# Decoder attention on one core: weighted values produced transposed, probabilities scaled before their transposes

## What was changed

The probabilities are divided by their row sums before they are transposed: the exponentials write the row sums too (`accum_out`), VectorE inverts them, and GpSimd multiplies. The product with the values is then formed transposed: the latent values are the weights, two heads' transposed probabilities the 256 columns, and two matmuls fill the lower and the upper 64 rows. The output transposes, the extra column of ones in `ckv` and the division after the product are gone. The engines' order within a step is new: queries, scores, the product of the step before, projection, then the transposes of the probabilities. The projection is spread over two steps of four, the absorptions get a bank of their own, the swapped halves are double-buffered and multiplied in place, and the wave parts in the last group start one step later.

```diff
-QUAD_PARTS = {6: (0,), 7: (1,), 8: (2,), 9: (3, 4), 10: (5,), 11: (6,), 12: (7, 8), 13: (9, 10), 14: (11,), 15: (12,)}
-BETWEEN = [(0, part) for part in range(13, PARTS)] + [(w, part) for w in range(1, WAVES) for part in range(PARTS)]
+QUAD_PARTS = {7: (0,), 8: (1,), 9: (2,), 10: (3, 4), 11: (5,), 12: (6,), 13: (7, 8), 14: (9, 10), 15: (11,)}
+BETWEEN = [(0, part) for part in range(12, PARTS)] + [(w, part) for w in range(1, WAVES) for part in range(PARTS)]
...
-MW_SLOTS = (6, 7, 8, 10)
-WO_SLOTS = (2, 3)
+MW_SLOTS = (6, 8, 10, 11)
+WO_SLOT = 2
+Y_SLOTS = (1, 2)
...
-        qs = sb(att, "qs", [128, CH])
-        qu = sb(att, "qu", [128, CH])
+        qs = sb(att, "qs", [128, 2, CH])
...
         nmax = sb(att, "nmax", [128, 2, HG])
+        rsum = sb(att, "rsum", [128, 2, HG])
+        pinv = sb(att, "pinv", [128, 2, HG])
         p = sb(att, "p", [128, 2, HG, S])
-        pT = sb(att, "pT", [128, HG, S])
-        rsum = sb(att, "rsum", [128, HG])
-        o = sb(att, "o", [128, HG, KVLR])
+        pT = sb(att, "pT", [128, 2, HG, S])
...
-        S_BANK, PT_BANK, PV_BANK, OT_BANK, Q_BANK, Y_BANK = 0, 2, 3, 4, 5, 6
-        WO_BANK, MW_BANK = Y_BANK, Y_BANK + 1
-        G_BANK, U_BANK, C_BANK, Z_BANK, W_BANK = 0, 2, 4, 5, 7
+        S_BANK, PT_BANK, PV_BANK, ABSORB_BANK, Q_BANK, Y_BANK = 0, 2, 3, 4, 5, 6
+        G_BANK, U_BANK, W_BANK, Z_BANK, C_BANK = 0, 2, 4, 5, 7
...
-            def times_sine(job):
+            def times_sine(job, par):
 
                 pool.wait_ge(qs_set, job + 1)
-                now(pool, q_set, job)
-                pool.tensor_tensor(by_b(qu[:, :]), by_b(qs[:, :]), over_b(rope[:, 1, :]), ALU.mult
-                                   ).then_inc(qu_set, 1)
+                part = by_b(qs[:, par, :])
+                pool.tensor_tensor(part, part, over_b(rope[:, 1, :]), ALU.mult).then_inc(qu_set, 1)
+
+            def scale_probs(n, m):
+
+                pool.wait_ge(pinv_set, n + 1)
+                pool.tensor_tensor(p[:, m % 2, :, :], p[:, m % 2, :, :],
+                                   pinv[:, m % 2, :].unsqueeze(2).to_broadcast([128, HG, S]), ALU.mult
+                                   ).then_inc(scaled, 1)
 
...
             def pool_group(gi, first, last):
                 for k in range(QUADS):
-                    if k + LEAD < QUADS or not last:
-                        times_sine(QUADS * gi + k + LEAD)
+                    m = k + LEAD - 1
+                    if m < QUADS or not last:
+                        times_sine(QUADS * gi + m, m % 2)
+                    scale_probs(QUADS * gi + k, k)
...
-                dve.tensor_tensor(part, part, qu[KVLR:, :], ALU.add).then_inc(q_set, 1)
+                dve.tensor_tensor(part, part, qs[KVLR:, m % 2, :], ALU.add).then_inc(q_set, 1)
 
...
-            def normalise(n):
-
-                pv = bank(PV_BANK)[:, 0:HG * (KVLR + 1)].rearrange("p (h c) -> p h c", h=HG)
-                dve.wait_ge(pv_done, n + 1)
-                dve.reciprocal(rsum[:, :], pv[:, :, KVLR]).then_inc(rsum_set, 1)
-                dve.wait_ge(rsum_set, n + 1)
-                now(dve, oT_done, n)
-                dve.tensor_tensor(o[:, :, :], pv[:, :, 0:KVLR],
-                                  rsum[:, :].unsqueeze(2).to_broadcast([128, HG, KVLR]), ALU.mult
-                                  ).then_inc(o_done, 1)
+            def invert_sums(n, m):
+
+                dve.wait_ge(p_done, n + 1)
+                dve.reciprocal(pinv[:, m % 2, :], rsum[:, m % 2, :]).then_inc(pinv_set, 1)
 
...
             def dve_group(gi, first, last):
                 for k in range(QUADS):
                     n = QUADS * gi + k
-                    if k or not first:
-                        normalise(n - 1)
-                    more = k + LEAD - 1 < QUADS or not last
-                    if more:
-                        take_query(n + LEAD - 1, k + LEAD - 1)
+                    invert_sums(n, k)
+                    if k + LEAD - 1 < QUADS or not last:
+                        add_sine(n + LEAD - 1, k + LEAD - 1)
                     if k + 1 < QUADS or not last:
                         negative_max(n + 1, k + 1)
-                    if more:
-                        add_sine(n + LEAD - 1, k + LEAD - 1)
+                    if k + LEAD < QUADS or not last:
+                        take_query(n + LEAD, k + LEAD)
                     if k or not first:
                         outputs_low(n - 1, k - 1 + QUADS)
-                    if k % BC == 1 and (k > 1 or not first):
-                        add_outputs(NCH * gi + k // BC - 1, (k // BC - 1) % NCH)
-                    if k in WO_SLOTS:
-                        j = WO_SLOTS.index(k)
-                        wo_low(NP * gi + j, j)
+                    for m in range(KT):
+                        if k % BC == Y_SLOTS[m] and (k >= BC or not first):
+                            add_outputs(NCH * gi + k // BC - 1, (k // BC - 1) % NCH, m)
+                    if k == WO_SLOT:
+                        wo_low(gi)
...
             def exponentials(n, m):
                 act.wait_ge(max_done, n + 1)
                 now(act, pT_done, n - 1)
                 for hd in range(HG):
                     last = act.activation(p[:, m % 2, hd, :], bank(S_BANK + m % 2)[:, hd * S:hd * S + S], ACT.Exp,
-                                          bias=nmax[:, m % 2, hd:hd + 1])
+                                          bias=nmax[:, m % 2, hd:hd + 1], accum_out=rsum[:, m % 2, hd:hd + 1])
                 last.then_inc(p_done, 1)
 
-            def probs_out(n):
+            def probs_out(n, m):
                 act.wait_ge(pT_done, n + 1)
-                now(act, pv_done, n)
-                act.activation(pT[:, :, :].rearrange("p h q -> p (h q)"), bank(PT_BANK), ACT.Copy
+                now(act, pv_done, n - 1)
+                act.activation(pT[:, m % 2, :, :].rearrange("p h q -> p (h q)"), bank(PT_BANK), ACT.Copy
                                ).then_inc(pT_set, 1)
 
...
-            def swap_halves(job):
-
-                half = DR // 2
+            def swap_halves(job, par):
+
+                half, out = DR // 2, qs[:, par, :]
                 act.wait_ge(qp_done, job + 1)
-                now(act, qu_set, job)
-                act.activation(qs[KVLR:KVLR + half, :], bank(Q_BANK)[KVLR + half:, :], ACT.Copy)
-                act.activation(qs[KVLR + half:, :], bank(Q_BANK)[KVLR:KVLR + half, :], ACT.Copy).then_inc(qs_set, 1)
+                now(act, q_set, job - 1)
+                act.activation(out[KVLR:KVLR + half, :], bank(Q_BANK)[KVLR + half:, :], ACT.Copy)
+                act.activation(out[KVLR + half:, :], bank(Q_BANK)[KVLR:KVLR + half, :], ACT.Copy).then_inc(qs_set, 1)
 
...
             def act_group(gi, first, last):
                 for k in range(QUADS):
-                    n = QUADS * gi + k
-                    probs_out(n)
+                    n, lead = QUADS * gi + k, k + LEAD
+                    if k or not first:
+                        probs_out(n - 1, k - 1 + QUADS)
+                    if lead < QUADS or not last:
+                        swap_halves(n + LEAD, lead % 2)
+                    if k or not first:
+                        outputs_high(n - 1, k - 1 + QUADS, NCH * gi + (k - 1) // BC)
                     if k + 1 < QUADS or not last:
                         exponentials(n + 1, k + 1)
-                    if k or not first:
-                        outputs_high(n - 1, k - 1 + QUADS, NCH * gi + (k - 1) // BC)
-                    if k + LEAD < QUADS or not last:
-                        swap_halves(n + LEAD)
-                    if k in WO_SLOTS:
-                        j = WO_SLOTS.index(k)
-                        wo_high(NP * gi + j, j, KT * NCH * gi)
+                    if k == WO_SLOT:
+                        wo_high(gi, KT * NCH * gi)
...
             def transpose_probs(n, m):
-                pe.wait_ge(p_done, n + 1)
+                pe.wait_ge(scaled, n + 1)
                 now(pe, pT_set, n)
...
             def weigh_values(n, m):
 
                 pe.wait_ge(pT_set, n + 1)
-                now(pe, o_done, n)
-                for j in range(HG):
-                    last = mm(bank(PV_BANK)[:, j * (KVLR + 1):(j + 1) * (KVLR + 1)], pT[:, j, :],
-                              ckv[:, m % QUADS, :], True, True)
+                now(pe, oTl_set, n)
+                for a in range(2):
+                    last = mm(bank(PV_BANK)[a * KVLR:(a + 1) * KVLR, 0:NP * S], ckv[:, m % QUADS, :],
+                              pT[:, m % 2, a::2, :], True, True)
                 last.then_inc(pv_done, 1)
 
-            def transpose_outputs(n):
-                pe.wait_ge(o_done, n + 1)
-                now(pe, oTl_set, n)
+            def project_outputs(it, par, gi, m):
+                if m == 0:
+                    pe.wait_ge(oTl_set, BC * (it + 1))
+                    pe.wait_ge(wol_set, gi + 1)
+                now(pe, y_added, KT * (it - 1) + m + 1)
```

(108 more changed lines are left out.)

39 lines of the change are left out of this document (20 added, 19 removed).

## What the kernel has to compute

```python
q = rms_norm(hidden @ q_a_w) @ q_b_w            # 32 heads of 128 + 64
c_kv, k_rot = split(hidden @ kv_a_w, 64)        # a latent of 64, shared by the heads
k_pass, v = split(rms_norm(c_kv) @ kv_b_w)      # per head 128 + 128
q_rot, k_rot = apply_rope(q_rot), apply_rope(k_rot)   # halves swapped, times sine
scores = (q_pass @ k_pass.T + q_rot @ k_rot.T) * 192 ** -0.5
p = softmax(where(causal, scores, min))         # 128 x 128 per head and batch
out = (p @ v).reshape(B, S, 32 * 128)
x = x + out @ o_w
```

## Baseline

| what | value |
|---|---|
| time, median of 3 | 1261.04 us |
| profiled execution: time, span | 1258.62 us, 1256.8 us |
| TensorE busy | 1095.7 us, 87% of the span |
| VectorE, ScalarE, GpSimd busy | 750.8, 619.3, 388.2 us |
| TensorE busy in 300 to 700 us | 387.02 of 400 us, granted clock 1.00 |
| TensorE busy in 700 to 820, 820 to 900 us | 87.61 of 120, 47.34 of 80 us |
| mean of one: row maximum, cosine product (VectorE) | 680, 684 ns |
| mean of one: exponential, swap copy (ScalarE) | 370, 587 ns |
| mean of one: sine product (GpSimd) | 1274 ns |

### Profiler output for the unedited kernel

The page is one execution under the profiler, slowest core; times in us unless marked ns, Lnnn a source line. Parts: engine busy times, 40 slices in busy tenths (PEclk is TensorE's granted clock), DMA queues, the critical chain, the costliest instruction groups (busy, mean ns, idle before and its releaser), DMA issues. The chain is left out here.

```text
span 1256.8 us, 19231 instructions
## 1 busy us (share of the span) xinstructions
PE 1095.7 (87%) x6140; PEld 900.8 (72%) x6140; DVE 750.8 (60%) x1388; ACT 619.3 (49%) x1412; POOL 388.2 (31%) x329
## 2 busy tenths in 40 slices
PE   6995899999999999999999987427888888887997
PEld 3673788888888888888878876315666676676786
DVE  1344566666666666666766866565665756656432
ACT  1222667666676666666666853224334343434322
POOL 1102222222222222222222531242452444435322
PEclk9885899999999999999999997658989999999999
DMA  4000000000000000000020100200000000000000
GB/s 147 1 1 30 22 2 30 22 31 1 21 29 21 29 0 21 29 21 8 21 79 0 50 22 9 74 27 1 9 0 26 8 0 0 25 8 0 17 1 17
DMA packets 11587, 27.00 MB, mean 21 GB/s; under 512 B 1609, under 2 KB 6025, under 8 KB 11529
## 3 DMA queue, kind: packets, MB, share of 16 engines
q1 hardware_dynamic: 11547, 26.49, 6.8%
HBM read 24.38 MB, written 2.10 MB: 21 GB/s over the span
## 5 line engine op out<-in xcount | busy, mean ns | idle before, releaser
L438 POOL TENSOR_TENSOR qu<-qs,rope 128x512 f32<-128x512 f32 x128 | 163.1, 1274 | 467.3 <-ACT qs L944 467.3
L920 ACT ACTIVATE p<-ps,nmax 128x128 f32<-128x128 f32 x512 | 145.8, 370 | 55.4 <-DVE nmax L630 50.9
L512 POOL TENSOR_TENSOR actl<-act_t,acth 128x512 fp32r<-128x512 f32 (+1 forms) x68 | 88.9, 1308 | 185.1 <-ACT acth L1041 184.9
L1050 PEld LDWEIGHTS ps<-ckv,pT 128*128 128x128 f32 x1024 | 134.4, 192 | 12.0 <-ACT pT L927 1.1
L1050 PEld LDWEIGHTS ps<-ka,qa 128*128 128x128 f32 x1024 | 137.0, 195 | 3.6
L1050 PE MATMUL ps<-ka,qa 128*128 128x128 f32 x1024 | 137.1, 278 | 0.0
L1041 ACT ACTIVATE acth<-act_t 128x512 fp32r<-128x512 f32 (+1 forms) x68 | 42.9, 631 | 177.9 <-DVE act_t L853 177.7
L1050 PE MATMUL ps<-ckv,pT 128*128 128x65 f32 x1024 | 129.1, 269 | 0.6 <-ACT pT L927 0.6
L927 ACT ACTIVATE pT<-ps 128x512 f32<-128x512 f32 x128 | 76.5, 598 | 104.2 <-PE ps L1201 104.0
L943 ACT ACTIVATE qs<-ps 32x512 f32<-32x512 f32 x128 | 75.4, 589 | 82.7 <-PE ps L1050 80.5
L648 DVE TENSOR_TENSOR oTl<-ps,oTh 128x256 fp32r<-128x256 f32 x128 | 54.3, 424 | 100.2 <-ACT oTh L934 100.1
(11 more groups left out here) (173 smaller groups left out, 2265.3 us busy)
## 6 DMA issues: line engine op xcount, KB each, us to landing
raw_m<-in_head SPq DMA_DIRECT2D x8, 896.0 KB, 4.7
raw_v<-in_head SPq DMA_DIRECT2D x8, 640.0 KB, 4.1
stage<-in_wgu SPq DMA_DIRECT2D x8, 528.0 KB, 3.6
x<-in_xT SPq DMA_DIRECT2D x4, 512.0 KB, 6.5
v<-in_ctx SPq DMA_DIRECT2D x8, 256.0 KB, 3.1
stage<-in_wd SPq DMA_DIRECT2D x4, 512.0 KB, 7.1
out<-x SPq DMA_DIRECT2D x4, 512.0 KB, 3.2
qaw<-in_qaw SPq DMA_DIRECT2D x1, 256.0 KB, 4.0
```

Of the source, the lines that this page charges most:

```text
L438: pool.tensor_tensor(by_b(qu[:, :]), by_b(qs[:, :]), over_b(rope[:, 1, :]), ALU.mult).then_inc(qu_set, 1)
L512: pool.tensor_tensor(actl[0:w, f % 3, :], act_t[0:w, f % 2, :], f32(acth[0:w, f % 3, :]), ALU.subtract).then_inc(actl_set, 1)
L920: last = act.activation(p[:, m % 2, hd, :], bank(S_BANK + m % 2)[:, hd * S:hd * S + S], ACT.Exp, bias=nmax[:, m % 2, hd:hd + 1])
L1050: return pe.matmul(out, lhsT, rhs, start=start, stop=stop, **kw)
```

## A guess before measuring

TensorE was taken to set the pace at 5.06 us a step; 0.69 us saved, 0.16 given back, 0.53 kept over 112 steps gives 59 us, against 6 us of added cost: 1208 us, 1178 to 1238 in 8 of 10 cases.

## Measured

Change in run time: +1.6%.

The changed kernel takes 1280.67 us, the median of 3 runs (1279.76 to 1281.89), against 1261.04 us: ratio 1.0162, 95% interval 1.0139 to 1.0185. It is slower, where 1208 us was forecast.

What follows compares the result with a forecast made beforehand.

Steps and rivals of the forecast that it cites:

- GpSimd's new load: GpSimd, each step: a second 1.3 us product, 2.6 us of 4.5 in all, with a whole step of lead.
- paced by the wave chain: Last of eight groups: the wave chain sets its pace, so only the other seven groups gain.
- the product with the values: TensorE, each step: weighing the values falls from 0.93 us to 0.58 us, 0.35 us saved.
- the output transposes: TensorE, each step: they go, with 0.23 us of weight loads and their wait of 0.11 us.
- the steps without projection: Half of the steps: a loop limits them to 4.0 us, where TensorE's own work would be about 3.7 us.
- The forecast average of 4.53 us: Steady steps: 4.37 us left on TensorE, 0.16 us given back on average; 0.53 us a step kept from 5.06 us.
- 59 was forecast: Seven of the eight groups: 0.53 us a step kept over 112 steps, 59 us.
- The loop that the forecast gave for these steps: Steps without projection: queries, scores 1.12 us, maximum 0.68, cosine product 0.68, handoffs about 0.4; 4.0 us in all.
- one more wave part and the row sums together: One more wave part after the last group and row sums on the exponentials: an estimated 6 us cost.
- The rival that the forecast named: Serial path from scores through GpSimd product to probability transposes exceeds its lead: 5.3 us steps, about 1290 us; slower, chance 0.09.

## Looking back

### Why the prediction was wrong

The change made the kernel slower, 1280.7 us against 1261.0 us, because its new order on GpSimd took away the lead of the sine product. With the sine product made one step ahead again, behind the probability product, and no other change, the kernel took 1210.4 us.

The forecast gave GpSimd's new load no time at all: two products per step, 2.6 us of 4.5, "with a whole step of lead". That step of the forecast failed. In the kernel before, GpSimd makes the sine product of a query job one step before VectorE adds it; in the changed one both fall into the same step, and VectorE's sum stands ahead of the row maximum and of the cosine product that frees the query bank. In four steps of each group GpSimd first stands up to 4.4 us at the low part of the absorbed rotary weights, until ScalarE has written the high part, 75.4 us between 300 and 700 us. The sine product behind it comes late, and through sum, maximum and cosine product TensorE's queries come up to 1.3 us late. A group of 16 steps takes about 81.9 us, where it takes 73.8 us without the wait. Part of that is a lower clock: in one group TensorE's granted clock was 0.52 for 3.5 us behind such a wait, and the step that followed, without a late product, took 5.10 us in place of 4.06.

- Main cause, shown three ways. With the low part one step later on GpSimd, and nothing else changed, the kernel took 1223.6 us where the changed one takes 1280.7 us. With the sum behind the maximum on VectorE, and GpSimd still waiting 62.7 us, it took 1209.3 us. With the low part left in its place but the sine product made a step ahead it took 1210.4 us. The same move of the low part in the kernel before changed nothing (ratio 0.9999, 0.9989 to 1.0008), but there the low part had no wait to lose.
- The last group was forecast to gain nothing, as "paced by the wave chain". It also holds five low parts of expert weights, four of them 2.4 us each, which wait up to 4.3 us for ScalarE in the same queue: its 15 intervals took 89.6 us in the changed kernel, and with both kinds of low part a step later 72.8 us, for 1209.6 us in all. In the kernel before they took 85.2 us, so the wave chain did not set that length.
- The work taken off TensorE was sized well: the product with the values 0.58 us forecast, 0.59 us measured, the output transposes gone. So were the steps without projection: 4.0 us forecast, 4.06 us measured where GpSimd is not in the way. The forecast average of 4.53 us makes 72.5 us a group; with the low part moved a group took 73.8 us, and the kernel before 80.5 us, so 0.42 us a step was kept where 0.53 was forecast.
- That the kernel takes 1209 to 1210 us without the waits, close to the forecast of 1208 us, is in part luck. With both kinds of low part a step later, the profile against that of the kernel before has seven groups 42 us shorter, where 59 was forecast, the last group 12 us shorter, where nothing was, and 9 us more behind the last scores.
- The loop that the forecast gave for these steps, queries, scores, maximum, cosine product, is theirs: in the kernel with both kinds of low part a step later and the sum last on VectorE, 1198.6 us, a maximum over half of the keys took eight more microseconds off.
- The forecast put 6 us on one more wave part and the row sums together, which is too little. From the last scores to the first matmul with the tokens' shares of the experts it takes 93.0 us against 86.4 us before, and in the kernel of 1198.6 us the wave a step earlier gave back 8.7 us. The row sums cost nothing in that kernel (1197.9 us without them), and about 6.7 us in the changed one.
- The rival that the forecast named, a serial path through the new GpSimd product that outgrows its lead, was on the right engine and in the main at the wrong instruction. With that product left out altogether the changed kernel still took 1263.4 us, with steps of 6.2 to 7.3 us in every group whose like take 4.06 and 4.9 us. The 17 us that came back are the product's share; beside it VectorE's late sum took 1.51 us in place of 0.69 us.

What would have shown it beforehand: of the 400 us between 300 and 700 us, GpSimd in the kernel before idles 289.7 us before the sine product, up to 5.6 us at a time, and VectorE's sum waits for it only 0.6 us in all. An engine so idle looks safe, but these figures say that it was idle because it waits, and that a step of lead hid the wait. The question was not how much it works, but what stands ahead of each product in its program order, and in which step its reader needs it.

### What to carry to other kernels

When work moves to an idle engine, write down for each of its instructions what stands ahead of it in program order, what that waits for, and in which step the reader needs the result; a lead of one step hid waits of up to 5.6 us here, and without it waits of up to 4.4 us were paid for. Put instructions that wait for another engine's late result behind those that are ready, or one step later, and put what depends on a slow engine last in the readers' order. When a change frees the busiest engine and the time does not fall, look for steps of the same make that differ in length, and see what the long ones have in common.

### What the runs showed of the hardware

- GpSimd and VectorE took turns where both read and wrote SBUF, the on-chip memory of the engines. VectorE's sum of 64x512, with both inputs in SBUF, takes 0.69 us when it starts first and 1.51 us when it starts just behind the start of a GpSimd product; that product takes 1.04 us when it starts first and 1.54 us when it starts while the sum runs. The lengths fit one waiting for the other to end: the sum ended 0.55 us behind the end of the product, and the product 0.90 us behind the end of the sum, each 0.14 us less than its own length. The Trainium skill, GPSIMD Engine Reference, section Specifications, says that the two engines share their SBUF interfaces and contend when a VectorE instruction has two SBUF inputs. The traces agree, with these lengths.
- A row sum on an exponential is an instruction of its own, 0.21 us each, which overlaps the next exponential in part: in the changed kernel the starts of exponentials are 0.34 us apart.
- Four passes of 256 columns into two halves of 64 rows took 0.59 us, where the eight passes of 128 columns of the scores, as many columns in all, take 0.98 us from their start to the next matmul's. What makes the difference was not tested.
- TensorE's granted clock was 0.97 between 300 and 700 us in the changed kernel and 1.00 before. Behind a wait of 1.34 us for the queries, which ended at 497.3 us, it was 0.52 from 497.9 to 501.4 us, the lower of its two levels, 1.2 and 2.4 GHz, and the eight passes of one step's scores took 1.86 us there in place of 1.05 us. From 501.4 us it was 1.00 again. Behind a wait as long, which ended at 444.5 us, it stayed at 1.00, so not every such wait lowers it. With VectorE's sum moved behind the maximum it was 1.00 between 300 and 700 us. So part of the time lost behind such waits is a lower clock, and not the wait itself.

```profile
495.90:497.90 2.00, 0.66 (x4) 0.51 (x4) 1.65 (x3) 1.33 (x8) 1.03 (x1) 0.99 0.00 0
497.90:501.40 3.50, 3.50 (x15) 2.62 (x13) 0.87 (x2) 1.84 (x5) 1.54 (x1) 0.52 0.00 0
501.40:504.00 2.60, 2.60 (x17) 1.96 (x17) 1.72 (x3) 1.91 (x11) 0.00 (x0) 1.00 0.00 0
```

These are stretches of the changed kernel: length, busy time of TensorE, its weight loads, VectorE, ScalarE and GpSimd with the number of instructions, and behind them the granted clock.
